# A recurrent layer with a gated feed-forward on 8 cores: the first pass reads its tokens in another order

**Trace summary.** The page is one execution under the profiler, slowest core; times in us unless marked ns, Lnnn a source line. Parts: engine busy times, 40 slices in busy tenths (PEclk is TensorE's granted clock), DMA queues, the critical chain, the costliest instruction groups (busy, mean ns, idle before and its releaser), DMA issues.

```text
span 2715.4 us, 33715 instructions; the slowest of 8 cores (2710.4 to 2715.4 us)
## 1 busy us (share of the span) xinstructions
PE 2663.9 (98%) x12352; PEld 1208.0 (44%) x12352; DVE 1841.4 (68%) x2565; ACT 702.4 (26%) x907; POOL 15.1 (1%) x33
## 2 busy tenths in 40 slices
PE   5999979999999999999999999999999999999999
PEld 2444434444444444444444444444444444444444
DVE  6996179486593857939488493874938669395783
ACT  5331013133131322313223131231313213132220
POOL 0000000000000000000000000000000000000000
PEclk9999999999999999999999999999999999999999
DMA  6766768464555555446554564545546555465542
GB/s 164 178 158 152 193 186 291 152 217 172 199 182 161 210 168 204 179 145 222 176 194 178 162 218 164 202 171 182 205 144 216 176 195 186 155 215 174 185 155 93
DMA packets 135906, 494.01 MB, mean 182 GB/s; under 512 B 67776, under 2 KB 67776, under 8 KB 86720
## 3 DMA queue, kind: packets, MB, share of 16 engines
q1 hardware_dynamic: 131712, 465.61, 49.7%
q0 software_dynamic: 3888, 26.22, 5.6%
q10 hardware_dynamic: 144, 0.03, 0.0%
HBM read 443.58 MB, written 58.72 MB: 185 GB/s over the span
## 4 chain that ended last, share of the span: by engine, by line
PE 96%; DMA 2%; DVE 1%; issue 0%; SPq 0%; ACT 0%; DVEq 0%; ACTq 0%; POOLq 0%
PE PS L485 28%; PE PS L498 28%; PE PS L513 14%; PE PS L470 14%; PE PS L392 4%; PE PS L371 4%; DMA xt<-x 2%; PE PS L357 2%; PE PS L410 1%; DMA ring<-w 0%; DVE pq L892 0%; DVE pq L895 0%; DVE xt L897 0%; SPq L259 0%; PE PS L339 0%
## 5 line engine op out<-in xcount | busy, mean ns | idle before, releaser
L485 PE MATMUL PS<-xT,ring 128*128 128x512 bf16 x3584 | 782.7, 379 | 0.0
L498 PE MATMUL PS<-ring,h 128*128 128x512 bf16 x3584 | 775.8, 379 | 0.0
L485 PEld LDWEIGHTS PS<-xT,ring 128*128 128x128 bf16 x3584 | 350.7, 98 | 422.9
L498 PEld LDWEIGHTS PS<-ring,h 128*128 128x128 bf16 x3584 | 350.7, 98 | 422.9
L603 ACT ACTIVATE h<-PS,par_s 128x512 bf16<-128x512 f32 x448 | 308.7, 689 | 437.9 <-PE PS L485 437.9
L470 PE MATMUL PS<-xT,ring 128*128 128x512 bf16 x1792 | 395.9, 379 | 0.0
L892 DVE SCALAR_TENSOR_TENSOR pq<-pq,lnp,PS 128x512 f32<-128x512 f32 x100 | 74.4, 744 | 459.3 <-PE PS L513 455.0
L842 DVE TENSOR_TENSOR_SCAN yy<-ab,carry,pq 128x512 f32<-128x512 f32 x256 | 314.1, 1269 | 0.0
L470 PEld LDWEIGHTS PS<-xT,ring 128*128 128x128 bf16 x1792 | 175.6, 98 | 211.2
L596 ACT ACTIVATE xn<-PS,ab 128x1024 bf16<-128x1024 f32 x112 | 125.0, 1116 | 454.7 <-PE PS L470 443.6
L610 ACT ACTIVATE gg<-gg 128x512 f32<-128x512 f32 x112 | 69.1, 629 | 639.2 <-DVE gg L879 639.0
(11 more groups left out here) (117 smaller groups left out, 1416.0 us busy)
## 6 DMA issues: line engine op xcount, KB each, us to landing
ring<-wb SPq DMA_DIRECT2D x336, 1024.0 KB, 4.9
xt<-x SPq DMA_DIRECT2D x72, 512.0 KB, 6.0
out<-xt SPq DMA_DIRECT2D x60, 512.0 KB, 7.9
wb<-ring SPq DMA_DIRECT2D x24, 1024.0 KB, 4.4
ring<-w POOLq DMA_DIRECT2D x23, 1024.0 KB, 9.5
x<-x SPq DMA_DIRECT2D x4, 512.0 KB, 7.7
out<-xt SPq DMA_DIRECT2D x8, 256.0 KB, 2.0
ring<-w POOLq DMA_DIRECT2D x2, 512.0 KB, 9.0
```

The source lines that it names most:

```text
L485: inst = eng.matmul(bk(4 + mi % 4), w[:, o:o + 128], xT[:, kc * N:(kc + 1) * N], start=(kc == 0), stop=(kc == CH - 1))
L498: inst = eng.matmul(bk(i - q + tb), h1[:, o:o + 128], w[:, kl * 512:(kl + 1) * 512], start=(q == 0 and kl == 0), stop=(q == 3 and kl == 7) ...
```

**Old kernel.**

| what | before |
|---|---|
| time, median of 3 runs | 2717.24 us (2717.01 to 2717.39) |
| the profiled execution's own time | 2716.41 us |
| its span on the slowest core | 2715.4 us |
| spans of the 8 cores | 2710.4 to 2715.4 us |
| TensorE (PE) matmuls busy | 2663.9 us, 98% of the span |
| VectorE (DVE) busy | 1841.4 us, 68% |
| ScalarE (ACT) busy | 702.4 us, 26% |
| chain that ended last, by engine | PE 96%, DMA 2%, DVE 1% |
| granted TensorE clock, mean of each core | 0.996 to 0.997 |

**Reference program.**

```python
def reference(x, nu_log, theta_log, B_re, B_im, C_re, C_im, D, gamma_log, W1, b1, W2, b2):
    xn = layernorm(x)                                  # over the 1024 features
    Lambda = exp(-exp(nu_log) + 1j * exp(theta_log))
    Bu = einsum('ph,blh->blp', (B_re + 1j * B_im) * exp(gamma_log)[:, None], xn)
    xs = scan over time of  xs[t] = Lambda * xs[t-1] + Bu[t]
    s = einsum('hp,blp->blh', C_re + 1j * C_im, xs).real + D * xn
    g = silu(relu(xn @ W1 + b1) @ W2 + b2)             # W1: 1024x4096, W2: 4096x1024
    return x + s * g
```

**Patch.** The tile x2 (set 2 in the first pass) shrinks to two blocks and lies over xT instead of h1; the other two blocks go to the scratch pq. Set 2 is read from the moment that W1 (blocks 0, 1) and the scans (blocks 2, 3) are done, and it is normalized between the gates of the first and of the second half of W2. The second reading of sets 0 and 1 is issued in four pieces of two blocks, each when the W2 chunk has been used that read the part of h1B lying over them; the last piece still follows the last W2 chunk. The skips of set 0 come before the second half's gate inputs on VectorE. GpSimd issues the second and third chunk's casts (n = 1 and 2) only when block 1 of set 1's tokens has landed.

```diff
-    x2 = sb_over("x2", [128, TB * H], F32, "h1", 8192)
+    x2 = sb_over("x2", [128, 2 * H], F32, "xT")
...
+    def x2_at(tb):
+        return (x2, x2, pq, pq)[tb][:, tb % 2 * H:(tb % 2 + 1) * H]
...
         def transpose(k):
             eng.wait_ge(t_w1, 32 * k)
             for tb in range(TB):
-                eng.wait_ge(a_norm, TB * k + tb + 1)
+                eng.wait_ge(a_norm, TB * k + (TB if k == 2 else tb + 1))
...
         for c in range(NCH):
-            if c == 21:
-                eng.wait_ge(t_w2, 12)
-                for tb in range(TB):
-                    eng.dma_start(x2[:, tb * H:(tb + 1) * H], x_rows(2, tb)).then_inc(d_x2, 16)
+            if c == 15:
+                eng.wait_ge(t_w1, 64)
+                for tb in range(2):
+                    eng.dma_start(x2_at(tb), x_rows(2, tb)).then_inc(d_x2, 16)
+            if c == 17:
+                eng.wait_ge(v_xs, 16)
+                for tb in range(2, TB):
+                    eng.dma_start(x2_at(tb), x_rows(2, tb)).then_inc(d_x2, 16)
+            if 19 <= c <= 22:
+                eng.wait_ge(*consumed(c - 3))
+                j = (c - 19) // 2
+                for tb in (2 * (c - 19) % 4, 2 * (c - 19) % 4 + 1):
+                    eng.dma_start(xt[j][:, tb * H:(tb + 1) * H], x_rows(j, tb)
+                                  ).then_inc(d_again[j], 16)
             if c == 22:
-                eng.wait_ge(t_w2, 16)
-                for j in range(2):
-                    for tb in range(TB):
-                        eng.dma_start(xt[j][:, tb * H:(tb + 1) * H], x_rows(j, tb)
-                                      ).then_inc(d_again[j], 16)
-            if c == 23:
                 transpose(2)
             keep(c)
...
         # gpsimd_program, for n in range(NCH)
+            if n == 1:
+                eng.wait_ge(d_x0[TB + 1], 16)
...
         # scalar_program
-        for h in range(2):
-            for j in range(2):
-                gate_two(j, h)
+        gate_two(0, 0)
+        gate_two(1, 0)
         ln_root(2)
         norm(2)
+        gate_two(0, 1)
+        gate_two(1, 1)
...
         # vector_program, first_pass
-            for h in range(2):
-                for j in range(2):
-                    for tb in range(TB):
-                        gate_in_two(j, h, tb)
+            for j in range(2):
+                for tb in range(TB):
+                    gate_in_two(j, 0, tb)
             ln_stats(2)
+            ln_finish(2)
+            eng.wait_ge(a_norm, 3 * TB)
             eng.wait_ge(d_again[0], 16 * TB)
             for tb in range(TB):
                 t = skip(0, 0, tb)
-            ln_finish(2)
-            eng.wait_ge(*t)
+            eng.wait_ge(*t)
+            for j in range(2):
+                for tb in range(TB):
+                    gate_in_two(j, 1, tb)
             eng.wait_ge(d_again[1], 16 * TB)
```

More of the change, by code:

```diff
@@ L546, in norm @@
                 eng.wait_ge(d_xT, 16 * TB * (k - 2))
-            src = x2 if k == 2 else xt[k % 2]
             for tb in range(TB):
                 o = 8 * (k % 3) + tb
-                eng.activation(xn[:, tb * H:(tb + 1) * H], src[:, tb * H:(tb + 1) * H],
+                src = x2_at(tb) if k == 2 else xt[k % 2][:, tb * H:(tb + 1) * H]
+                eng.activation(xn[:, tb * H:(tb + 1) * H], src,
                                AF.Identity, scale=lnp[:, o:o + 1], bias=lnp[:, o + 4:o + 5]
@@ L699, in ln_stats @@
                 eng.wait_ge(*x_landed(k))
-            src = x2 if k == 2 else xt[k % 2]
             for tb in range(TB):
+                src = x2_at(tb) if k == 2 else xt[k % 2][:, tb * H:(tb + 1) * H]
                 for j in range(2):
                     done = mark(eng.bn_stats(st[:, tb * 12 + 6 * j:tb * 12 + 6 * j + 6],
-                                             src[:, tb * H + 512 * j:tb * H + 512 * j + 512]))
+                                             src[:, 512 * j:512 * j + 512]))
             o = 8 * (k % 3)
```

**After the run.** Faster: a run takes 0.76% less time than it did.

| what | before | after |
|---|---|---|
| time, median | 2717.31 us (2717.01 to 2717.82, 4 runs) | 2695.44 us (2694.46 to 2701.20, 4 runs) |
| ratio to before | 1 | 0.9924 (95% interval 0.9907 to 0.9941) |
| profiled execution: time, span of the slowest core (core 5 in both) | 2716.41, 2715.4 us | 2695.34, 2694.3 us |
| end of the first pass on that core | 390.06 us | 368.98 us |

The kernel became 21.9 us faster, and in the profiled executions the whole of it is in the first pass: on the slowest core that pass ends 21.08 us earlier, and the span is 21.1 us shorter. The four runs after are not equally close: in the one of 2701.20 us one core took 2700.1 us and the other seven 2690.1 to 2695.1 us; that run left no trace, so what held this core up is not known.

What follows compares the result with a forecast made beforehand. The prediction took TensorE to bound the kernel, busy 98% of the span and 96% of the chain of waits. It summed 2717.2 - 17.4 - 6 = about 2694 us, 8 times in 10 between 2689 and 2703 us.

Steps and rivals of the forecast that it cites:

- 17.4 us at the end of the first pass: End of first pass: with tokens issued earlier, four C chunks run without a stall, ending at 372.6 instead of 390.1 us.
- 6 us at its start: Start of the kernel: of TensorE's waits of 5.83 and 5.50 us the first mostly stays, the second goes; about 6 us.
- The step on the margin: In C: last 1 MB lands by about 328 us; eighth bank free at 355.8 us, wanted at 357.1 us; 1.3 us spare.
- the first finished bank of C: After W2: claimed at 317.3 + 2 x 13.8 + 1.7 = 332.8 us, with the last tokens landing before it.
- off the path: First pass: normalizing the third set earlier only frees the scratch that the skips need; no gain counted for it.
- the first mostly stays: Start: TensorE's 5.83 us wait for an eviction mostly stays, as the W1 chunk is cast later.
- near 36 us: Start: the held W1 chunk, cast from about 24 us, lands near 36 us, at 9.5 us plus shared transfers.
- The rest: After the first pass: later sets keep TensorE full, so the shift should carry to the end.

**Why the prediction was right.**

The forecast was 2694 us, between 2689 and 2703 us, with two terms: 17.4 us at the end of the first pass and 6 us at its start. The measured time was 2695.4 us, 21.9 us less than before. In what follows W2 is the second product of the feed-forward, C the product behind it that ends the pass, and a combine the step of VectorE that frees one of the banks in which TensorE sums up C. Times of the kernel are beside 2716.5 us for the kernel before, that of the changed kernel beside 2717.3 us.

**The main cause: the stall of C at the end of the first pass is gone.** Before, the first sets' tokens were read a second time only after W2; the last landed 33.5 us after its end (317.3 to 350.8 us), VectorE's combines started then, and TensorE stood idle for 15.0 us in seven waits for freed banks. After, on that core, the tokens are there when the first bank of C is done, the combines start at once, and C runs without a wait: from the end of W2 to the end of C it took 72.74 us before and 55.25 us after, a difference of 17.49 us where 17.4 us had been forecast. With the end of the pass changed and the casts not held, the kernel took 2700.3 us beside 2716.5 us, so this part is worth 16.2 us of the 21.9 us; on the slowest core of that run 2.4 us of waits were left in C.

**The step on the margin held, closely.** The forecast had the last megabyte land some 11 us after W2, and TensorE want the eighth bank 1.3 us after VectorE frees it. On the slowest core the margin was 0.5 us; on another the last tokens took 15.85 us and TensorE lost 0.9 us. That no more was lost is in part luck: 1.3 us to spare is little beside landing times that differ by microseconds from core to core. One product in that step was written wrongly: the first finished bank of C comes 13.8 + 1.7 us after W2, not 2 x 13.8 + 1.7 us; the 332.8 us that it gave is the sum with one 13.8, and it is the one used.

**Wrong in the mechanism: it takes both moves to meet that margin.** The forecast put the gain down to reading the tokens in pieces during W2 and called the early normalizing of the third set off the path. The change made both moves, so the sum did not suffer from it, but that was luck, and the runs correct it. With the casts held in all of them, the kernel took 2711.0 us with neither move, 2707.5 us with the pieces alone, 2707.0 us with the third set's early reading and normalizing alone (a single run), and 2695.4 us with both. The third set is on the path in two ways when it comes late. Its statistics stand ahead of the skips and combines in VectorE's list: with its 2 MB still read during the last W2 chunk, VectorE waited 17.2 us for them on a slow core, and then 3.3 us more for the first sets' tokens. And its bytes move in the same stretch: the last megabyte of those tokens took 27.16 us to land there, 16.46 us on a quick core, and the stall of C was 11.2 and 1.2 us. With all 4 MB of the second reading left to the end, and the third set out of the way, the last tokens landed 24.6 us after their issue and the stall was 9.8 us. On the slowest core of the changed kernel the combines began 15.65 us after the end of W2 with half a microsecond to spare, so some 16 us is the limit. With the pieces alone they began 17.5 us after it on a quick core and 29.9 us on a slow one, with the early third set alone 29.7 us: each move alone misses it.

**The start: the right mechanism, with one piece mis-sized.** The forecast was about 6 us: the second and third cast are held until the second set's tokens are in, so of TensorE's two waits of 5.83 and 5.50 us the second goes, while the first mostly stays, because the held W1 chunk (weights of the feed-forward's first product) is cast later. With the hold alone the kernel took 2711.0 us beside 2716.5 us, 5.6 us less. The second wait is gone, and what ends the first is now the cast itself; but the first did not stay at 5.83 us, it grew to 8.8 us with the hold alone and to 8.47 us in the changed kernel. On the slowest core of the changed kernel that cast landed at 39.55 us, not near 36 us: it was issued at 26.25 us, not 24 us, and took 13.30 us, not the 12 us that had been allowed (the median of 9.5 us plus shared transfers). So W2 starts there only 3.55 us earlier (206.77 to 203.22 us). Averaged over the eight cores it starts 4.2 us earlier than before in the changed kernel and 4.8 us with the hold alone. In the profiled execution with the hold alone, W2 on the slowest core starts 4.5 us earlier (206.77 to 202.29 us) and the time is 4.5 us shorter (2716.41 to 2711.87 us). The traces bear out 4 to 5 us; what more the medians show, up to 5.6 us, is not located.

**The rest held.** From the end of the first pass to the end of the span the slowest core took 2325.3 us before and after, so the 21.08 us that the pass gained stand undiminished in the span (2715.4 to 2694.3 us).

**What stays open.** Why, with the pieces alone, one core's last piece lands 11 us later than another's was not taken apart. The slow core issued its last token reads 2.6 us after its W2 ended, behind a cast that took 14.34 us, the quick one 0.9 us after its own. But the cast ahead is not needed for the delay: another slow core of that execution had none in its chain, issued 0.9 us after W2, and its last tokens took 29.21 us. What the trace does show is that each of the three quick cores had begun W2 2.3 to 3.4 us before its neighbour, and that in the fourth pair, 1.65 us apart, neither was quick; no run changed which core is ahead, so this is a lead and not a cause. Nor does a run separate the third set's bytes from its place in VectorE's list.

**What to carry to other kernels.**

Where an engine waits for data read back at a stage's end, look for the moment at which each part of its buffer is last read, and issue that part then; here this, with the next stage's reads moved too, turned a stall of 15 us into a margin of half a microsecond. Count all transfers that fall into the same stretch, also those for later work: here moving 2 MB for the next stage out of the way was needed as much as moving the reading itself, and either alone gave a quarter of the gain. At the start of a kernel, holding back weight transfers that are not the next thing needed can let the tokens through (here the wait of 5.50 us for them went), and the price is the later landing of the chunk held (here a wait of 8.47 us in place of 5.83 us).

**What the runs showed of the hardware that had not been expected.**

Neighbouring cores come out unlike after a stretch full of transfers, and mostly one of the two is quick. In the kernel with the pieces alone, the cores came out as pairs (0 and 1, 2 and 3, and so on): in 19 of the 24 pairs of its six runs one core took 2690 to 2692 us and its neighbour 2702 to 2707 us, in the other five both took 2699 us or more, and in none were both quick. The program, the clock (0.997 to 0.999) and the amount of data are the same on each.

The Trainium skill, page HBM Reference, section Specifications (TRN2), says that the two NeuronCores of a memory domain share its bandwidth. If neighbouring numbers are such a domain, the pairs fit that, as do the landing times of the last megabyte on neighbours: 16.46 us on core 4 beside 25.16 us on core 5, and 17.21 us on core 6 beside 27.16 us on core 7. That the neighbour is the cause is not shown; no run here stopped one core of a pair.

A cast of 1 MB landed after 9.0 us in the median of the changed kernel and after 13.30 us at its start, beside the rest of the tokens and another cast: here the median of the whole pass was too low a price for a transfer in the busiest stretch.
